# Turning the first operands on TensorE and joining three programs into one, in a gated cross-attention layer with experts

**Profiler page.** How to read it: one execution, slowest core, us unless ns; L and a number is a source line. 1 busy time by engine, 2 the same in 40 slices (tenths; PEclk the granted TensorE clock), 3 DMA queues, 4 the chain that set the end, 5 groups by cost and what they waited for, 6 DMA issues and landing times. The chain is left out here.

```text
span 2372.7 us, 46798 instructions
## 1 busy us (share of the span) xinstructions
PE 2227.0 (94%) x16737; PEld 1607.9 (68%) x16737; DVE 1632.3 (69%) x3440; ACT 1134.9 (48%) x1602; POOL 146.7 (6%) x143
## 2 busy tenths in 40 slices
PE   3899999999999999999879999499999999999998
PEld 2788888888888888888634444265564656556563
DVE  5788888888888888886946668456464555646450
ACT  4565555545555555454623334254463635446360
POOL 0000000000000000000012112101011010101101
PEclk9999999999999999999989999699999999999999
DMA  9901110011111001102255443333334353333421
GB/s 234 265 28 46 44 45 21 24 45 45 45 44 45 27 18 45 45 27 96 92 197 195 185 170 143 110 98 89 102 89 111 136 133 98 93 102 89 109 81 22
DMA packets 175435, 215.41 MB, mean 91 GB/s; under 512 B 116580, under 2 KB 116708, under 8 KB 167132
## 3 DMA queue, kind: packets, MB, share of 16 engines
q1 hardware_dynamic: 164444, 193.75, 25.1%
q0 software_dynamic: 10880, 20.52, 4.4%
HBM read 123.66 MB, written 71.52 MB: 82 GB/s over the span
## 5 line engine op out<-in xcount | busy, mean ns | idle before, releaser
L1248 PE MATMUL ps<-arena 128*128 128x256 f16 x4800 | 560.0, 276 | 58.7 <-DMA arena<-arena 48.6
L1266 PE MATMUL ps<-arena 128*128 (+1 forms) x4864 | 560.5, 273 | 9.9 <-DVE arena L820 8.0
L1248 PEld LDWEIGHTS ps<-arena 128*128 128x128 f16 x4800 | 472.7, 99 | 125.0 <-issue 39.9
L1266 PEld LDWEIGHTS ps<-arena 128*128 128x128 f16 x4864 | 475.1, 98 | 70.2 <-issue 9.5
L1894 PE MATMUL ps<-arena 128*128 128x320 f16 x3072 | 421.2, 300 | 23.2 <-DMA arena<-rows 23.2
L1909 PE MATMUL ps<-arena 128*128 128x512 f16 x1920 | 415.7, 379 | 0.0
L1894 PEld LDWEIGHTS ps<-arena 128*128 128x128 f16 x3072 | 301.6, 98 | 142.6 <-issue 23.3
L1909 PEld LDWEIGHTS ps<-arena 128*128 128x128 f16 x1920 | 187.9, 98 | 225.3
L1124 ACT ACTIVATE arena<-ps,arena (+1 forms) x192 | 148.8, 775 | 293.5 <-PE ps L1248 293.5
L1643 PE MATMUL ps<-arena 128*128 128x512 f16 x1080 | 248.8, 389 | 6.4 <-PEq L444 4.3
L1816 DVE SCALAR_TENSOR_TENSOR arena<-arena 128x640 f16<-128x640 f32 x128 | 113.1, 883 | 131.7 <-ACT arena L1861 131.7
(11 more groups left out here) (241 smaller groups left out, 1796.1 us busy)
## 6 DMA issues: line engine op xcount, KB each, us to landing
arena<-in_L_ffn_w SPq DMA_DIRECT2D x64, 1024.0 KB, 10.5
arena<-feats SPq DMA_DIRECT2D x16, 1536.0 KB
arena<-in_x SPq DMA_DIRECT2D x32, 512.0 KB, 3.9
feats<-arena SPq DMA_DIRECT2D x16, 1024.0 KB, 3.9
rows<-arena SPq DMA_DIRECT2D x1, 10320.0 KB, 31.3
feats<-arena SPq DMA_DIRECT2D x16, 512.0 KB, 3.5
out<-arena SPq DMA_DIRECT2D x16, 512.0 KB, 2.8
arena<-in_L_xattn_W_qv SPq DMA_DIRECT2D x4, 1024.0 KB, 9.7
```

The costliest lines, as they stand in the source:

```text
L1248: mm = pe.matmul(out, ctxT[:, 2 * t + h, s, k, :], query[:, r, k, :], start=(k == 0 and s + r == 0), stop=(k == KD - 1 and s == 1))
L1266: mm = pe.matmul(psA[:, k, :], ctxN[:, 2 * t + h, s, k * P:(k + 1) * P], prob[:, bass.ds(a % 3, 1), r, h, :].rearrange("p o i -> p (o i)") ...
```

**Old kernel.**

| what | value |
|---|---|
| time, median of three runs | 2373.12 us (2372.64 to 2373.97) |
| the profiled execution, its time and span | 2374.48 us, 2372.7 us |
| TensorE, busy and share of the span | 2227.0 us, 94% |
| VectorE | 1632.3 us, 69% |
| ScalarE | 1134.9 us, 48% |
| GpSimd | 146.7 us, 6% |
| DMA, packets of the hardware queue | 25.1% of 16 engines |
| first matmul | 28.97 us |
| first matmul of the experts | 1527.07 us |

**Task.**

```python
# x: 4096 x 512, ctx: 3202 x 512, 8 experts of 512 -> 2048 -> 512, top 2, capacity 1280
def reference(x, ctx, g_xattn, g_ffn, w_sim, b_sim, W_qv, b_qv, w_router, b_router, w1, b1, w2, b2):
    c = layernorm(x)
    Sim = (c @ wa)[:, None] + (ctx @ wb)[None, :] + (c * wc) @ ctx.T + b_sim      # wa, wb, wc = w_sim
    hq_hat = softmax(Sim, axis=1) @ ctx
    hc_bar = softmax(max(Sim, axis=1), axis=0) @ c
    x = x + tanh(g_xattn) * (concat([c, hq_hat, c * hq_hat, c * hc_bar]) @ W_qv + b_qv)
    y = layernorm(x)
    topv, topi = top_k(softmax(y @ w_router + b_router), 2)
    buf = rows of y by expert, in the order in which they come, at most 1280 an expert
    h = gelu(buf @ w1 + b1)
    o = h @ w2 + b2
    return x + tanh(g_ffn) * (weighted mean of the two experts' rows of o)
```

**Patch.** The first four ctx pairs and the first block's query rows are turned by TensorE into PSUM, and copied from there to SBUF by ScalarE (the even tiles) and VectorE (the odd ones); the DMA queue turns from the fifth pair on, and issues all ctx loads ahead of any transpose. In the last iteration of attention the products go to other PSUM banks, feature slice by feature slice, and the block before is read out later. The fold of the pooled row into W_qv is spread over four steps. The three blocks become one: each stage returns five functions, and one program per engine calls them one after the other; what the block's end separated is now separated by semaphores. In the merge the counts of a block come half an iteration later (after the first part of the next block but one), VectorE's second half of the routing goes to the start of that iteration, the bias is added ahead of the wait for the merge, and the splits of the first expert's weights move from the last iteration into the ones before.

```diff
 class MergeOperands:
     def fold_hc(self, dve):
         ...
-        for k in range(self.KD):
-            s.step(dve.scalar_tensor_tensor(out=self.W[:, k, :], ...))
+    def fold_part(self, dve, k):
+        ...
+        s.step(dve.scalar_tensor_tensor(out=self.W[:, k, :], ...))
 def attention(...):
+    BY_PE = 4
-    psA = ps[:, 2:6, 0:IB]
-    unread = [ps[:, 2 + 2 * v:4 + 2 * v, :].rearrange("p n i -> p (n i)") for v in range(2)]
+    psA = [ps[:, 2 + k, 0:IB] for k in range(KD)]
+    psA_last = [ps[:, n, 0:IB] for n in (0, 1, 7, 6)]
+    psL_last = ps[:, 4, 0:IB]
+    unread = ps[:, 2:4, :].rearrange("p n i -> p (n i)")
+    psT = [ps[:, 4 + h, :].bitcast(F16).rearrange("p (s k i) -> p s k i", s=2, i=P) for h in range(2)]
+    psQ = [ps[:, 6 + q, :].bitcast(F16).rearrange("p (s k i) -> p s k i", s=2, i=P) for q in range(QT)]
     # sync
             load_ctx(2)
             load_ctx(3)
-            turn_q0()
-            turn_ctx(0)
             load_ctx(4)
-            turn_ctx(1)
-            load_ctx(5)
             ...
+        load_ctx(5)
             turn_e(0)
-            turn_ctx(2)
             mg.load_small(sp)
-            turn_ctx(3)
             ...
-            for t in range(4, 8):
+        for t in range(BY_PE, 8):
                 turn_ctx(t)
     # vector
+        def turned_odd(t):
+            dve.wait_ge(ct_done, 2 * t + 2)
+            dve.tensor_copy(ctxT[:, 2 * t + 1], psT[1]).then_inc(ct_dve, 1)
             for t in range(NP):
                 if t + 2 < NP:
                     split_low(t + 2)
+            if t + 1 < BY_PE:
+                turned_odd(t + 1)
             ...
             def iteration(b, first=False, last=False, norms=True):
-                if not first:
+            if not first and not last:
                     take_acc(b - 2)
                 ...
                 low_and_sum(a0, 0)
+            if last:
+                take_acc(b - 2)
                 ...
-                        if t == 9:
+                    if t == 8:
                             mg.scales(dve)
-                        if t == 10:
                             mg.fold_hc(dve)
+                    if t >= 9:
+                        mg.fold_part(dve, t - 9)
     # scalar
+        def turned_even(t):
+            act.wait_ge(ct_done, 2 * t + 1)
+            act.copy(ctxT[:, 2 * t], psT[0]).then_inc(ct_act, 1)
     # tensor
+        def turn_ctx(t):
+            for h in range(2):
+                pe.wait_ge(c_lo, 2 * t + h + 1)
+                if t:
+                    pe.wait_ge((ct_act, ct_dve)[h], t)
+                for s in range(2):
+                    for k in range(KD):
+                        mm = pe.transpose(psT[h][:, s, k, :], ctxN[:, 2 * t + h, s, k * P:(k + 1) * P], ident)
+                mm.then_inc(ct_done, 1)
+        def products_last(b, t):
+            a = (b - 1) * NP + t
+            pe.wait_ge(p_ready, a + 1)
+            for k in range(KD):
+                if t == 0 and k == KD - 1:
+                    pe.wait_ge(acc_step, ACK * (b - 2) + 1)
+                for h in range(2):
+                    mm = products_of(a, t, h, k, psA_last)
+            mm.then_inc(av_done, 1)
 def merge_and_route(...):
     # vector
         def y_part(b, v, q, first=False):
-                dve.wait_ge(y_done, QT * b + q + 1)
                 s.link(dve.tensor_tensor(x2[v][:, q, :], x2[v][:, q, :], bqb, ALU.add))
+            dve.wait_ge(y_done, QT * b + q + 1)
             ...
-            dve.wait_ge(made, 5)
             ...
-        def body(b, v, n, routed=True):
+        def body(b, v, n, routed=2):
                 dve.wait_ge(x_loaded[v], 16 * (n + 1))
+            if routed == 2:
+                route_2(b - 2, v, n - 1)
                 y_part(b, v, 0)
                 if routed:
                     route_1(b - 1)
                 y_part(b, v, 1)
                 norm_part(b, v, n)
-                if routed:
-                    route_2(b - 1, 1 - v, n if v else n - 1)
     # vector and scalar: the splits of the first expert's weights
-                    for c in (2 * m, 2 * m + 1):
+    SPLITS = {2: (0, 1, 2), 3: (3, 4, 5), 4: (6, 7)}
+                for c in SPLITS.get(m, ()):
     # tensor
             def body(b, v, n, old=True):
                 pe.wait_ge(f_loaded[v], 16 * (n + 1))
                 merge(b, v, 0, 0, old)
+            if old:
+                counts(b - 2)
                 merge(b, v, 0, 1, old)
                 ...
                 turn_rows(b - 1, 1 - v)
                 merge(b, v, 1, 0, old)
                 router(b - 1)
                 merge(b, v, 1, 1, old)
-                counts(b - 1)
 def experts(...):
     # sync
+        for v in range(2):
+            sp.wait_ge(sent[v], 16 * rows_sent)
             turn_rows(0)
 def gated_layer(...):
-        attention(nc, ps, ...)
-        merge_and_route(nc, ps, ...)
-        experts(nc, ps, ...)
+        sp_1, pool_1, dve_1, act_1, pe_1 = attention(nc, st, ps, ...)
+        sp_2, pool_2, dve_2, act_2, pe_2, sent = merge_and_route(nc, st, ps, ...)
+        sp_3, pool_3, dve_3, act_3, pe_3 = experts(nc, st, ps, ..., sent, NI // P)
+        block = st.enter_context(nc.Block())
+        @block.tensor
+        def _(pe):
+            pe_1(pe)
+            pe_2(pe)
+            pe_3(pe)
+        ...
```

More of the change, by code:

```diff
@@ L360, in low, with attention @@
                                  in1=self.Wt[:, k, 0, :], op0=ALU.mult, op1=ALU.subtract).then_inc(self.w_lo, 1)
-def attention(nc, ps, arena, cst, x, ctx, w_sim, b_sim, feats, rows, hc_out, mg):
+def attention(nc, st, ps, arena, cst, x, ctx, w_sim, b_sim, feats, rows, hc_out, mg):
     D = x.shape[1]
@@ new lines, in attention @@
+    rows_blank, l_ready = sem("rows_blank"), sem("l_ready")
+    f_hi, f_eh, f_lo, f_out = (sem(s) for s in ("f_hi", "f_eh", "f_lo", "f_out"))
+    hc_step, hc_w, e_step = (sem(s) for s in ("hc_step", "hc_w", "e_step"))
+    sp_passed, dve_passed = sem("sp_passed"), sem("dve_passed")
+    mg.f_lo, mg.f_all = f_lo, KD * NB
+    LK = 5 * QT + 2
+    QK = QT * (KD + 2)
+    ACK, HK, EK, DK = KD + 1, 5, 2 * KD, 2
+    GK = 4 * len(PAIRS) + 1
+    TK = QT * JR + 1
+    COPIES = (0, 32, 64)
+    FIRST = [first for first, _ in PAIRS]
@@ L1046, in _ @@
-                if t == 11:
-                    tail_low()
-                    common_scale()
-            running_max(0, NP - 1)
-            tail_columns(1)
-            merge_maxima(0)
-            maxima(0)
-            iteration(1, first=True)
-            with dve.Fori(2, NB - 1) as b:
-                iteration(b)
-            iteration(NB - 1, norms=False)
-            iteration(NB, last=True, norms=False)
-            for k in range(FT):
-                mg.low(dve, k)
-            take_acc(NB - 1)
@@ new lines, in iteration @@
+                    low_and_sum(a0 + t + 1, t + 1)
+                elif t + 2 == NP:
+                    low_and_sum_last(a0 + t + 1)
+                if t + 3 < NP:
+                    subtract(a0 + t + 3)
+                if not last and 0 < t <= NP - AHEAD:
+                    running_max(b, t + AHEAD - 1)
+                if not first and t < KD:
+                    products(b - 2, t)
+                if not first and 1 <= t <= KD:
+                    lows(b - 2, t - 1)
+                if 1 <= t <= KD:
+                    pool_part(b - 1, t - 1)
@@ new lines, in iteration @@
+                if norms:
+                    if t == 9:
+                        dve.wait_ge(qk_done, NP * (b + 1))
+                        tail_columns(b + 1)
+                    if t in (8, 11):
+                        query(b + 1, (t - 8) // 3)
+                    if t in (10, 12):
+                        query_lo(b + 1, (t - 10) // 2)
+                if t + 1 == NP:
+                    fold_sums(b - 1)
+                if first and t == 9:
+                    value_bound()
+                if first and t == 12:
+                    value_scale()
@@ new lines, in vector @@
+        norm(0)
+        query_rows(0)
+        row_scales(0)
+        query_rows(1)
+        query_rows_lo(0)
+        query_rows_lo(1)
+        dve.wait_ge(made, 4)
+        dve.tensor_copy(ident, identf).then_inc(eye, 1)
+        split_low(0)
+        row_scales(1)
+        split_low(1)
+        dve.wait_ge(q0_done, 2)
+        dve.tensor_copy(q0[:, :, :, P:2 * P], psQ[1]).then_inc(q0_ready, 1)
+        turned_odd(0)
+        norm_lo(0)
+        dve.wait_ge(wcol_loaded, 32)
+        s.step(dve.tensor_scalar(wq[:, 0, :], wcol[:, 0, :], qscale[:, 0:1], None, ALU.mult))
@@ new lines, in vector @@
+        s.link(dve.tensor_scalar(wq[:, 1, :], wcol[:, 1, :], qscale[:, 0:1], 1 / LN_SCALE, ALU.mult, ALU.mult))
+        row_scales(2)
+        for t in range(NP):
+            if t + 2 < NP:
+                split_low(t + 2)
+            if t + 1 < BY_PE:
+                turned_odd(t + 1)
+            if t >= 1:
+                running_max(0, t - 1)
+            if t in (1, 4, 7):
```

(304 more changed lines are left out.)

2094 lines of the change are left out of this document (912 added, 1182 removed).

**Outcome.** The kernel now needs 1.6% less time.

The changed kernel takes 2336.72 us, the median of four runs (2335.5 to 2339.69), against 2373.55 us in four runs of the kernel before beside them. The ratio is 0.9841, with a 95% interval from 0.9824 to 0.9859: 36.8 us less. The profiled execution has a span of 2333.8 us, 38.9 us less than before; it was the fastest of its four, and the one profiled before took longer (2374.48 us) than the four beside it, so some 2 us of the 38.9 come from which executions were profiled.

What follows compares the result with a forecast made beforehand. TensorE, busy 94% of the span, was taken to bound the kernel, so only its waits could shrink; 8, 15, 2, 16 and 6 us sum to 47 us, from 2373.1 to 2326 us, range 2312 to 2346.

Steps and rivals of the forecast that it cites:

- The main cause, the counts: In the merge, counts wait ten times for VectorE, 19.6 us; used half an iteration later, 16 us were taken off.
- The feared other way: PSUM copies delay ScalarE and VectorE; late rows cost the merge 5 us an iteration, 80 us, near 2400 us; slower 0.04.
- From attention to merge: Between attention and merge, without the block's end, VectorE does the first rows under the second merge: 15 us off.
- The start: At the start, turning query rows and four ctx pairs on TensorE starts it some 4 us earlier; 8 us off.
- The accumulators: Between attention and merge, the accumulators no longer wait: 2 us off.
- From merge to experts: Between merge and experts, 6 us off the 23.2 us wait, with the expert splits taken out of the tail.

**Why the prediction was right, and where it was wrong.**

The forecast was 2326 us with a range from 2312 to 2346 us; 2336.7 us lies within it. The direction and most terms held, one term was far off, one was mostly given back at once, and the cause that was named for a third was not the one. The gains by place are told here by marks: the starts of the same matmul in the traces before and after, subtracted. The merge's iterations gave 3.9 us more than forecast and made up for some of the miss, so the time within the range does not bear out every step.

**The main cause, the counts (forecast 16 us).** In the merge two small matmuls count on a mask that VectorE makes late in each iteration; TensorE waited ten times for it, 19.6 us in all. With the counts half an iteration later the waits fell to 5.7 us, and the merge's iterations gained 19.9 us by the marks. With the old order put back alone, of the counts and of VectorE's second half of the routing, the kernel took 2353.6 us instead of 2336.7: 16.9 of the 36.8 us hang on this. The term was mis-sized by little; where the other 3 us of the merge come from was not told apart. The feared other way, rows turned so late that TensorE waits 5 us for them in each iteration, did not come: these waits were 0.25 to 1.5 us in four late iterations.

**From attention to merge (forecast 15 us): the step that failed.** The prediction said that without the block's end VectorE normalizes the first rows under the second merge, so that three losses go: 4.35 us of idle TensorE at the block's end, a wait of 9.2 us for the rows, and 36 matmuls that took 9.6 instead of 7.9 us. They did go: the rows are waited for 1.5 us. But TensorE ran into the next thing, 10.6 us for the third block's features, and only 4.3 us were left. The sync engine issues 4 MB of expert weights first; before, these were through when VectorE began with its store, and now block 0's store and, after it, block 2's load come behind them. With the weights issued after two iterations, and nothing else changed, this wait was gone (1.5 us were left, two merges later) and the kernel took 2328.7 us. The prediction costed the wait it saw, and not what the earlier store would meet.

Nor was the block's end the main thing that made the first rows late. With three blocks again, and all else of the change kept, the rows were waited for only 0.8 us. Before the change VectorE stood 14.2 us ahead of its first work in the merge:

```profile
1203.62 0.23 DVE L1553 CAST arena<-arena 128x128 f16<-128x128 f32 x1 [14.20 <-POOL arena L1434]
```

Some 4 us of it are the block's end; the rest, up to 1203.6 us, is a wait for constants that GpSimd began to make at 1193.7 us. The change has this wait after the first block. That moving it is what helped follows from these rows; it has no run of its own.

**The start (forecast 8 us).** The marks gave 8.8 us, but the reason was only half right. With the four ctx pairs turned by the DMA queue again, and VectorE's program kept at its length, the kernel took 2336.9 us, the same as the change; 2.2 us were lost at the first transpose of maxima, which ends the start. The other 6.6 us are left, by subtraction, to the query rows on TensorE and the loads ahead of the transposes; neither has a run of its own.

**The accumulators (forecast 2 us).** 2.1 us were gained between the last transpose of maxima and the sum of the last products' weights. But right behind it the first merge waits 1.15 us for VectorE to split W_qv, for which it did not wait before, and at its first matmul 0.8 us of the 2.1 are left. So the wait for the accumulators was cut as forecast, and most of it came back as the next wait.

**From merge to experts (forecast 6 us).** 6.1 us, most of it the end of a block: from the last store of rows to their transpose 7.95 us passed before the change, 2.25 us in one program, and 8.0 us with three blocks again.

**The end of the program (not forecast).** One joined program takes 11.3 us from its last store to the end of the span, three blocks take 8.6 us. What it does in these 2.7 us no row shows.

The terms measured are 8.8 us at the start, 1.3 in the passes of attention's loop, 2.1 less 1.3 at the accumulators, 4.3 from attention to merge, 19.9 in the merge's iterations and 6.1 from merge to experts, less 2.4 at the end. They make up, but for rounding, the 38.9 us by which the span is shorter. Neither the passes of the loop nor the loss at the end had been forecast.

**What to carry to other kernels.**

Where TensorE waits for a small result of VectorE once an iteration, it can pay to put its use half an iteration later: that gave more here (16.9 us) than joining three programs (about 2 us, or 7 with the weights out of the way). When a start is moved forward, look at what then comes to stand ahead of its stores and loads in the queue; a large load that isn't needed yet should go behind the small transfers that are. A loop that is slower after an edit ahead of it may have moved in memory: look for idle time with no releaser and for packets on the instruction queue, and restore the length before judging the edit.

**What the runs showed of the hardware.**

With the first four ctx pairs turned by the DMA queue, four small VectorE instructions ahead of attention's loop made the kernel faster by 11.5 us in all. Without them VectorE stopped in each of twelve passes for 2.6 and for 1.6 us, and the instruction queue carried 64 packets from 160 to 1100 us; with them there were no such stops, and 5 packets. The kernel before the change had such a stop too, twelve times, up to 2.6 us, with 65 packets, but it cost little: a pass took 68.87 us, and 68.77 after the change, where VectorE waits up to 2.6 us at about the same place for TensorE. The Trainium skill, in "Runtime: NRT & Kernel Launch", section "Instruction fetch mechanics", says that most engines hold two blocks of 16 KiB of instructions, and that a taken branch to a target outside of them has to fetch it before going on. The packets that come with each pass agree with that; which blocks the loop lay in, no row shows.

The end of an inner block left TensorE idle for 4.4 us between attention and merge. Between merge and experts 5.7 us more passed from GpSimd's last store to the next transpose with three blocks than with one. The joined program, in return, ended 2.7 us later after its last store than the one in three blocks.
